# Expert units sized in steps of 64 rows, with a third TensorE body for 320 rows

**Trace summary.** How to read it: one execution, slowest core, us unless ns; L and a number is a source line. 1 busy time by engine, 2 the same in 40 slices (tenths; PEclk the granted TensorE clock), 3 DMA queues, 4 the chain that set the end, 5 groups by cost and what they waited for, 6 DMA issues and landing times.

```text
span 1883.5 us, 37415 instructions
## 1 busy us (share of the span) xinstructions
PE 1745.4 (93%) x13578; PEld 1429.9 (76%) x13579; DVE 984.9 (52%) x2158; ACT 842.9 (45%) x1477; POOL 1060.9 (56%) x787
## 2 busy tenths in 40 slices
PE   8999999999999999999999867899999999999990
PEld 7677777777767777777776645799999889998880
DVE  3566576666666657657666665323323342433424
ACT  4454554554544545454455434433333443534420
POOL 2355555464555555546556355655555575756864
PEclk9999999999999999999999967999999999999995
DMA  6223123123122222312312313544344454544545
GB/s 211 77 62 96 46 70 100 41 70 105 36 84 91 66 75 71 96 46 70 97 45 70 108 28 119 208 151 158 123 164 145 138 202 145 206 157 149 192 127 173
DMA packets 103283, 208.01 MB, mean 110 GB/s; under 512 B 11368, under 2 KB 62248, under 8 KB 102508
## 3 DMA queue, kind: packets, MB, share of 16 engines
q1 hardware_dynamic: 90220, 173.53, 28.2%
q0 software_dynamic: 10880, 28.34, 4.8%
q10 hardware_dynamic: 2048, 4.33, 0.7%
HBM read 148.60 MB, written 57.54 MB: 109 GB/s over the span
## 4 chain that ended last, share of the span: by engine, by line
PE 77%; DVE 9%; issue 6%; ACT 4%; DMA 2%; POOL 1%; SPq 1%; POOLq 0%; DVEq 0%; ACTq 0%
PE ph L1405 17%; PE py L1418 6%; PE py L1419 6%; PE py L1417 6%; PE psc L490 4%; PE po L505 4%; PE pa L380 4%; PE pa L388 3%; PE pt L525 3%; PE pa L381 3%; PE pa L382 3%; PE pa L390 3%; PE pa L389 3%; PE pt L438 2%; PE pm L490 2%
## 5 line engine op out<-in xcount | busy, mean ns | idle before, releaser
L1465 POOL TENSOR_TENSOR wl<-wraw,wh 128x1024 fp32r<-128x1024 f32 x172 | 408.8, 2397 | 153.2 <-ACT wh L1442 139.8
L723 ACT ACTIVATE prob<-prob,mkey 122x400 f32<-122x400 f32 x384 | 218.0, 620 | 202.5 <-DVE prob L862 202.2
L1455 DVE CAST hh<-ph 128x384 fp32r<-128x384 f32 (+1 forms) x176 | 96.0, 546 | 396.9 <-ACT ph L1434 396.4
L1160 POOL TENSOR_TENSOR acc<-prob 122x800 f32<-122x800 f32 x64 | 121.6, 1900 | 309.6 <-ACT prob L723 309.6
L1434 ACT ACTIVATE ph<-ph,b 128x384 f32<-128x384 f32 (+1 forms) x176 | 96.0, 545 | 370.9 <-PE ph L1405 370.9
L1405 PE MATMUL ph<-xh,wh 128*128 128x384 f32 (+1 forms) x704 | 225.9, 321 | 7.8 <-issue 7.8
L1405 PE MATMUL ph<-xh,wl 128*128 128x384 f32 (+1 forms) x704 | 225.1, 320 | 0.0
L1405 PE MATMUL ph<-xl,wh 128*128 128x384 f32 (+1 forms) x704 | 224.6, 319 | 0.0
L862 DVE TENSOR_TENSOR prob<-psc,shift 122x400 f32<-122x400 f32 x256 | 134.6, 567 | 149.3 <-PE po L505 143.8
L380 PE MATMUL pa<-ch,wkh 128*128 128x366 f32 x512 | 189.7, 371 | 12.1 <-DVE kl L872 7.7
L880 DVE CUSTOM_DVE_ANT_0 junk<-pm,mrow 100x732 bf16<-100x732 f32 x128 | 117.9, 921 | 151.2 <-PE psc L463 116.2
(11 more groups left out here) (195 smaller groups left out, 3934.6 us busy)
## 6 DMA issues: line engine op xcount, KB each, us to landing
wraw<-in_W SPq DMA_DIRECT2D x176, 512.0 KB, 4.5
expert_slots<-zero SPq DMA_DIRECT2D x32, 1024.0 KB, 9.4
craw<-in_ctx SPq DMA_DIRECT2D x16, 732.0 KB, 6.3
craw<-in_ctx SPq DMA_DIRECT2D x16, 712.0 KB, 5.4
xr<-expert_slots SPq DMA_DIRECT2D x10, 768.0 KB
expert_slots<-y POOLq DMA_DIRECT2D x7, 768.0 KB, 4.0
xn<-in_x SPq DMA_DIRECT2D x16, 200.0 KB
x<-in_x SPq DMA_DIRECT2D x16, 200.0 KB
```

The lines of the kernel that those rows point to most:

```text
L723: act.activation(prob[0:KT, t, :], prob[0:KT, t, :], ACT.Exp, bias=mkey[:, bass.ds(NT * b + t, 1)], scale=SCALE).then_inc(p_ready, 1)
L1465: pool.tensor_tensor(wl[j % RING][:, :, :], wraw[(j // 2) % RAW][:, :, j % 2, :], f32(wh[j % RING][:, :, :]), ALU.subtract).then_inc(e_lo, 1)
```

**Old kernel.**

| what | value |
|---|---|
| time, median of 3 runs | 1887.73 us (1886.63 to 1888.45) |
| the profiled execution's own time | 1885.03 us |
| its span | 1883.5 us |
| TensorE busy | 1745.4 us (93%) |
| GpSimd busy | 1060.9 us (56%) |
| VectorE busy | 984.9 us (52%) |
| ScalarE busy | 842.9 us (45%) |
| TensorE's share of the chain that ended last | 77% |
| loads of a unit's rows (`xr`) | 10, of 768 KB |

**Computes.**

```python
logits = xf @ Wr + br                       # 1600 tokens, 8 experts
topv, _ = lax.top_k(logits, 2)
masked = jnp.where(logits >= topv[:, 1:2], logits, -jnp.inf)
weights = softmax(masked)
h = gelu(einsum('td,edh->eth', xf, W1) + b1[:, None, :])       # 512 -> 2048
expert_out = einsum('eth,ehd->etd', h, W2) + b2[:, None, :]    # 2048 -> 512
out = einsum('etd,te->td', expert_out, weights)
```

**Change tried.** Sizes and starts of units are counted in steps of 64 rows, not 128. A unit may have 256, 320 or 384 rows; for each count of rows the table takes the combination with the least estimated TensorE work. TensorE has a third body, for 320 rows, in which the last block of the second product has 64 rows. A unit of 320 rows is stored in two transfers. The semaphore of the stores advances by 32 per unit.

```diff
+STEP = P // 2
+MOST = SLOTS // STEP
+CHUNKS = -(-B * LQ // STEP)
-def unit_sizes(chunks):
-
-    if chunks == 0:
-        return [0] * ROUNDS
-    units = -(-chunks // NS)
-    return [max(2, chunks // units + (r < chunks % units)) if r < units else 0 for r in range(ROUNDS)]
-
+def unit_sizes(steps):
+
+    def work(size):
+        return 12 * max(0.12, 0.006 + 0.000445 * size * STEP) + 0.702 * -(-size // 2)
+
+    some = [c for u in range(ROUNDS + 1) for c in itertools.combinations_with_replacement((6, 5, 4), u) if sum(c) >= steps]
+    best = min(some, key=lambda c: sum(work(size) for size in c))
+    return list(best) + [0] * (ROUNDS - len(best))
...
         def by_size(eng, n, size, body):
 
-            with eng.If(size < 3):
-                body(n, 2)
-            with eng.If(size > 2):
-                body(n, 3)
+            with eng.If(size < 5):
+                body(n, 4)
+            with eng.If(size > 4):
+                with eng.If(size < 6):
+                    body(n, 5)
+                with eng.If(size > 5):
+                    body(n, 6)
...
             a, b = j == 0, j == NJ - 1
-            for k in range(size):
-                h_h, h_l = hh[j % HRING][:, k * P:(k + 1) * P], hl[j % HRING][:, k * P:(k + 1) * P]
-                pe.matmul(py[:, k, :], h_h, wh[j % RING][:, 1, :], start=a, stop=False)
-                pe.matmul(py[:, k, :], h_h, wl[j % RING][:, 1, :], start=False, stop=False)
-                last = pe.matmul(py[:, k, :], h_l, wh[j % RING][:, 1, :], start=False, stop=b)
+            for k in range(-(-size // 2)):
+                rows = min(P, size * STEP - k * P)
+                h_h, h_l = hh[j % HRING][:, k * P:k * P + rows], hl[j % HRING][:, k * P:k * P + rows]
+                pe.matmul(py[0:rows, k, :], h_h, wh[j % RING][:, 1, :], start=a, stop=False)
+                pe.matmul(py[0:rows, k, :], h_h, wl[j % RING][:, 1, :], start=False, stop=False)
+                last = pe.matmul(py[0:rows, k, :], h_l, wh[j % RING][:, 1, :], start=False, stop=b)
             last.then_inc(w2_done, 1)
...
         def tensor(pe):
             def body(n, size):
-                u, cols = n + 1, size * P
+                u, cols = n + 1, size * STEP
...
             def store(row, k):
 
-                pool.dma_start(A["slots"][bass.ds(row, k * P), :].rearrange("(s p) d -> p s d", p=P),
-                               y[:, 0:k, :]).then_inc(y_out, 16)
+                full = k // 2
+                pool.dma_start(A["slots"][bass.ds(row, full * P), :].rearrange("(s p) d -> p s d", p=P),
+                               y[:, 0:full, :]).then_inc(y_out, 16 if k % 2 else YO)
+                if k % 2:
+                    pool.dma_start(A["slots"][bass.ds(row + full * P, STEP), :], y[0:STEP, full, :]).then_inc(y_out, 16)
```

More of the change, by code:

```diff
@@ L1 @@
+import itertools
 from collections import namedtuple
@@ L39 @@
 RAW = 4
-CHUNKS = -(-B * LQ // P)
+STEP = P // 2
+MOST = SLOTS // STEP
+CHUNKS = -(-B * LQ // STEP)
 NU = E * ROUNDS
@@ L653, in tensor @@
             gate_product(B, "epi", B - 1)
-            unit0.second(pe, 0, 0, FIRST // P)
+            unit0.second(pe, 0, 0, FIRST // STEP)
             unit0.first(pe, 0, 3, FIRST)
             positions(B, "epi", B - 1)
-            unit0.second(pe, 0, 1, FIRST // P)
+            unit0.second(pe, 0, 1, FIRST // STEP)
             unit0.first(pe, 0, 4, FIRST)
-            unit0.second(pe, 0, 2, FIRST // P)
+            unit0.second(pe, 0, 2, FIRST // STEP)
             unit0.first(pe, 0, 5, FIRST)
@@ L665, in tensor @@
             pe.matmul(pt[0:1, P // 2 + 1:P // 2 + 2], ones[0:NU, 0:1], active, start=True, stop=True).then_inc(t_ready, 1)
-            unit0.second(pe, 0, 3, FIRST // P)
+            unit0.second(pe, 0, 3, FIRST // STEP)
             unit0.first(pe, 0, 6, FIRST)
@@ L1326, in expert_phase @@
         C_LO, C_W2, C_XS, C_GELU, C_HLO, C_YC, C_YO = 2 * RAW, RING, 2, 2, 2, 1, 16
+        YO = 32
         table_ready = A["table_ready"]
@@ L1340, in over_units @@
             with eng.Fori(0, a) as i:
-                with eng.If(entry(eng, T_SIZE, i * (b * c), NS) > 0):
+                with eng.If(entry(eng, T_SIZE, i * (b * c), MOST) > 0):
                     with eng.Fori(0, b) as j:
-                        with eng.If(entry(eng, T_SIZE, i * (b * c) + j * c, NS) > 0):
+                        with eng.If(entry(eng, T_SIZE, i * (b * c) + j * c, MOST) > 0):
                             with eng.Fori(0, c) as k:
                                 n = i * (b * c) + j * c + k
-                                size = entry(eng, T_SIZE, n, NS)
+                                size = entry(eng, T_SIZE, n, MOST)
                                 with eng.If(size > 0):
@@ L1350, in by_size @@
         def by_size(eng, n, size, body):
-            with eng.If(size < 3):
-                body(n, 2)
-            with eng.If(size > 2):
-                body(n, 3)
+            with eng.If(size < 5):
[5 more added lines that the diff above has]
+                    body(n, 6)
         def following(eng, n):
-            return entry(eng, T_SIZE, n + 1, NS)
+            return entry(eng, T_SIZE, n + 1, MOST)
         def load_first(sp):
@@ L1540, in body @@
                 second(pe, u, NJ - 1, size)
-            second(pe, 0, 4, FIRST // P)
+            second(pe, 0, 4, FIRST // STEP)
             for j in range(7, NJ):
                 first(pe, 0, j, FIRST)
-                second(pe, 0, j - 2, FIRST // P)
+                second(pe, 0, j - 2, FIRST // STEP)
             transposes(pe, 1, (0, 1), NS)
-            second(pe, 0, NJ - 2, FIRST // P)
+            second(pe, 0, NJ - 2, FIRST // STEP)
             transposes(pe, 1, (2, 3), NS)
-            second(pe, 0, NJ - 1, FIRST // P)
+            second(pe, 0, NJ - 1, FIRST // STEP)
             over_units(pe, lambda n, size: by_size(pe, n, size, body))
@@ L1596, in add_bias @@
                 dve.wait_ge(w2_done, C_W2 + NJ * u + NJ)
-                dve.wait_ge(y_out, C_YO + 16 * u)
+                dve.wait_ge(y_out, C_YO + YO * u)
                 dve.wait_ge(b2_in, 32)
@@ L1684, in unit @@
                             if j == 6:
-                                pool.wait_ge(y_out, C_YO + 16 * u)
+                                pool.wait_ge(y_out, C_YO + YO * u)
                                 alone(pool, A["passed"])
@@ L1703, in gpsimd @@
             alone(pool, A["passed"])
-            store(tie * SPARE, FIRST // P)
+            store(tie * SPARE, FIRST // STEP)
             over_units(pool, unit)
-            pool.wait_ge(y_out, C_YO + 16 * total)
+            pool.wait_ge(y_out, C_YO + YO * total)
             alone(pool, A["passed"])
@@ L1802, in unit_constants @@
     return np.concatenate([
-        np.tile(np.arange(CHUNKS) * P, (NU, 1)),
+        np.tile(np.arange(CHUNKS) * STEP, (NU, 1)),
         np.tile(np.diff(sizes, axis=0).T, (E, 1)),
-        np.tile(np.diff(starts, axis=0).T * P, (E, 1)),
+        np.tile(np.diff(starts, axis=0).T * STEP, (E, 1)),
         expert * ROWS,
```

**Predicted.** The prediction took TensorE to bound the stretch from 1300 us to the end. Three or four smaller units would save 16 to 22 us, 18.5 in the middle, against about 1 us of added costs: 1870 us, range 1861 to 1880.

**Effect.** The edit cost 2.6% of the run time.

The changed kernel took 1936.05 us (median of 4 runs, 1934.15 to 1936.62) against 1887.18 us before (4 runs): ratio 1.026, 95% interval 1.0243 to 1.0276. It is 49 us slower. The spans of the two profiled executions are 1935.0 and 1883.5 us, 51.5 us apart.

A forecast was written before the change was run, and what follows sets the result against it.

The forecast's parts named there:

- TensorE bounds the expert stage, and GpSimd has slack: From 1300 us on TensorE waits 2.0 us in all; GpSimd's weight splitting needs about 38 us of a unit's some 67.
- three or four units shrink and give back 5.4 us each: First product at 320 columns instead of 384: 0.34 us saved per block, 16 blocks a unit; 16 to 22 us in all.
- nothing is saved in the second product where its last block has only 64 rows: Second product, third block, now of 64 rows: still needs its three matmuls streaming 512 weight columns, so saves nothing.
- together about 1 us: Cost of a further branch per unit, a second store for odd units and a longer table on VectorE: about 1 us.
- The other side: Branches and larger program stop TensorE at each unit: 2.5 us more at ten units, about 1897 us; slower chance 0.03.

**Why the prediction was wrong.**

The forecast was 1870 us, and the kernel took 1936.05.

**That TensorE bounds the expert stage, and GpSimd has slack: right.** No wait for GpSimd appears at the starts of units in the changed kernel, nor in the kernel with all sizes in one body (1874.7 us), where no stalls give GpSimd time, though units are shorter in both.

**That three or four units shrink and give back 5.4 us each: right.** Four did. A block of 12 matmuls at 320 columns takes 1.76 us against 2.10 at 384; over four units of 16 blocks about 22 us came back, as the traces of before and after show.

**That nothing is saved in the second product where its last block has only 64 rows: right.** Its matmuls with 64 rows stationary start 0.23 us apart, like those with 128.

**That the further branch, the second store and the longer table cost "together about 1 us": this is the step that failed.** The branch was priced as one comparison, and the 700-odd instructions that came with it as nothing. The main cause of the measured outcome is the length of TensorE's program inside the loop over units. The third body made the loop of 1,434 instructions one of 2,194, and from then on the engine's instructions no longer stayed held from one unit to the next: from 1270 us to the end the changed kernel fetched 52 blocks of 16 KB of program, the kernel before none. TensorE stood 61.5 us at the starts of ten units, against 7.8 us before, and each long stand lowered its clock to 1.2 GHz for the first matmuls, another 15.3 us. Together that is 69 us against some 22 us saved. Runs show the cause from both sides. With only the third body taken away, table and stores left as changed, the kernel took 1890.7 us against 1886.2 before, some 3 us more by the ratio of 1.0016. With a third body put into the kernel before that no unit ever runs, it took 1965.0 us. With the new sizes kept and all three in one body, the loop being 130 instructions shorter than before the change, it took 1874.7 us, 14.6 us less than the kernel before.

**The other side was named, with too small a price and too small a chance.** The prediction said that a larger program might stop TensorE at each unit "as before the first one", at 2.5 us a unit, and gave all slower cases together 0.03. The waits grew by 5.4 us a unit on the mean and the reduced clock added 1.5. The trace before held a hint, which the prediction doesn't use: the stretch in which TensorE hardly waited was a loop, and the instruction queue has no row behind 1270 us, so that the loop was no longer fetched. How much longer it might become, that trace doesn't show.

The Trainium skill, in "Runtime: NRT & Kernel Launch", section "Instruction fetch mechanics", says that TensorE holds 128 KiB of instructions, 2,048 of them, refilled in blocks of 16 KiB, and that a taken branch whose target isn't in the current window of two blocks forces a fetch before execution goes on. The packets of about 16.4 KB and the stalls at the jumps agree with this case's traces. The window of two blocks doesn't: the kernel before jumps back over 1,434 instructions, more than five packets, and fetched nothing behind 1270 us. Nor were all 2,048 of use: a loop of 1,799 (the kernel before with half a body that never runs, 1969.4 us) and one of 1,960 (320 and 384 rows sharing a body, 1912.8 us) were fetched again, and one of 1,621 (with a quarter of such a body, 1893.5 us) was not. Here the limit lies between 1,621 and 1,799.

**What stays open.** Why half a body that never runs costs as much as a whole one (77.4 us of waits against 75.4, with 125 packets against 145) isn't settled; between two units of 384 rows the wait was 14.5 to 14.9 us with the half and 12.2 to 12.5 with the whole, and from 384 to 256 rows it was nothing twice and 5.2 us once with the half and 3.3 to 3.6 with the whole. In the changed kernel a wait behind a unit of 320 rows was 8.5 to 13.0 us, behind one of 384 rows 3.3 and 6.9 us, and behind one of 256 rows 0.4 to 2.0 us; that the jump back finds the start of the loop still held behind the first body fits this, but is only argued. The next unit counts too: behind 320 rows it was 8.5 us before a unit of 256 rows, and 12.5 and 13.0 before a larger one. And no run moved a loop of the same length against the borders of the 16 KB blocks, so whether the limit counts instructions or the blocks that they touch isn't known.

**What to carry to other kernels.**

That a further copy of a body inside a run-time loop seldom runs does not make it free: count the instructions of the loop on each engine, and look in the trace whether the instruction queue is silent while it runs. Near the limit, put what differs behind a comparison within one body (here jumps inside a block left no gap between matmuls) rather than copy the body. And price a stall of TensorE with the slow matmuls behind it: here 53.7 us of stalls brought 15.3 us more.

**What the runs showed that was not expected.**

- Instructions of which not one runs can cost a kernel 4%: 365 of them, which took TensorE's loop from 1,434 to 1,799, took the kernel from 1886.19 to 1969.42 us, where 187 cost 0.3%. Between the two lies a step, not a slope.
- Beyond the step the cost did not grow with the length in the two kernels that do the same work: 1969.42 us at 1,799 instructions, 1964.99 at 2,191.
- The wait before the first unit of the loop is itself a matter of the program's layout: 1.73 us with one body, 5.77 with two, 5.70 in the changed kernel, whose first unit runs the middle one of three, 7.97 where 320 and 384 rows share the second of two, and 10.87, 11.09 and 10.88 with a quarter, a half and a whole of a body that never runs before the one that does.
